# Rotary pair swap by SBUF-to-SBUF transfers, layer-norm statistics by bn_aggr, and most loads issued from ScalarE's queue

### Which function is being tuned?

```python
x = x + _layernorm(attn(_layernorm(x)))        # 16 heads of 8 channels, 32 features
x = x + _layernorm(token_mix_ffn(_layernorm(x)))
x = x + _layernorm(linear_recurrence(_layernorm(x)))
x = x + _layernorm(routed_ffn(_layernorm(x)))  # 8 experts, 2 per token, and a shared one

# attn
q, k, v = split(x @ w_qkv.T)
t1, t2 = t[..., 0::2], t[..., 1::2]            # t is q or k, positions from the second on
re, im = t1 * cos - t2 * sin, t1 * sin + t2 * cos   # interleaved again
phi = exp(sorf(t) - sum(t * t) / 2) / sqrt(32)
out = (q_phi @ (k_phi.T @ v)) / (q_phi @ sum(k_phi)) @ w_out.T
```

### What does the change do?

TensorE computes q and k once. ScalarE copies each from PSUM to SBUF, two DMAs issued by SyncE copy the odd partitions onto the even ones of a second tile and the even onto the odd, and VectorE multiplies the two SBUF tiles and adds them. In the steady rounds VectorE does its rotation of k after chunk 5 and of q after chunk 7 (before: after chunks 3 and 5), and ScalarE's squares move back likewise. The five small operations of an aggregation become four `bn_aggr`, and the root's factors change with them. All loads but the first seven and the second block's are issued by ScalarE, ahead of its first work and after the first weights have landed. Some waits are added for tiles that are shared, the fill and drain rounds are written out, and the order of the rest on each engine stays.

```diff
         def aggregate(dve, stats, m, par, seen, done, b):
-            dve.wait_ge(seen, 4 * b + 1)
-            s = stats[:, par, :, :]
-            dve.tensor_tensor(m[:, par, :, 2], s[:, :, 1], s[:, :, 4], ALU.subtract).then_inc(seen, 1)
-            dve.tensor_tensor(m[:, par, :, 3], s[:, :, 2], s[:, :, 5], ALU.add)
-            dve.tensor_tensor(m[:, par, :, 0], s[:, :, 1], s[:, :, 4], ALU.add)
-            dve.wait_ge(seen, 4 * b + 2)
-            dve.scalar_tensor_tensor(out=m[:, par, :, 4], in0=m[:, par, :, 2], scalar=D / 4.0,
-                                     in1=m[:, par, :, 2], op0=ALU.mult, op1=ALU.mult).then_inc(seen, 2)
-            dve.wait_ge(seen, 4 * b + 4)
-            dve.tensor_tensor(m[:, par, :, 1], m[:, par, :, 3], m[:, par, :, 4], ALU.add).then_inc(done, 1)
+            dve.wait_ge(seen, b + 1)
+            for i in range(TPB):
+                ins = dve.bn_aggr(m[:, par, i, :], stats[:, par, i, :])
+            ins.then_inc(done, 1)
...
         def a_products_pe(pe, b, n):
-            m = 2 - 2 * n
-            plain, swapped = a_banks(b)[1 + n]
+            m = 1 - n
+            k = a_banks(b)[1 + n]
...
-            pe.matmul(banks[swapped][:, :], wqkv_sb[:, (m + 1) * D:(m + 2) * D], xta[:, :],
-                      start=True, stop=True).then_inc(a_qs, 1)
...
         def a_cat_dve(dve, b, n):
...
-            dve.tensor_tensor(rot[:, 0, :], banks[plain][:, :], cst[:, C_COS + pos:C_COS + pos + TB],
+            dve.tensor_tensor(rot[:, :], linear(b, n), cst[:, C_COS + pos:C_COS + pos + TB],
                               ALU.mult).then_inc(a_rot, 1)
-            dve.wait_ge(a_qs, 2 * b + n + 1)
-            dve.tensor_tensor(rot[:, 1, :], banks[swapped][:, :], cst[:, C_SIN + pos:C_SIN + pos + TB],
+            dve.wait_ge(a_swap[n], 2 * 16 * (b + 1))
+            dve.tensor_tensor(swapped[:, n, :], swapped[:, n, :], cst[:, C_SIN + pos:C_SIN + pos + TB],
                               ALU.mult).then_inc(a_rot, 1)
...
+        def a_raw_act(act, b, n):
+            act.wait_ge(a_q, 2 * b + n + 1)
...
+            act.activation(linear(b, n), banks[a_banks(b)[1 + n]][:, :], ACT.Copy).then_inc(a_raw, 1)
+
+        def a_swap_sp(sp, b, n):
+            sp.wait_ge(a_raw, 2 * b + n + 1)
+            after(sp, a_catr, 2 * b + n - 1)
+            sp.dma_start(swapped[0:P:2, n, :], linear(b, n)[1:P:2, :]).then_inc(a_swap[n], 16)
+            sp.dma_start(swapped[1:P:2, n, :], linear(b, n)[0:P:2, :]).then_inc(a_swap[n], 16)
...
         @block.scalar
         def _(act):
+            act.wait_ge(l_consts, 32)
+            act.dma_start(wout_sb[:, :], wout).then_inc(l_attn, 16)
+            load_x(act, 2, NB, l_x[2])
+            for dst, src in ((wr_sb, wr), (wk_sb, wk), (wv_sb, wv), (mu_sb, mu)):
+                act.dma_start(dst[:, :], src).then_inc(l_mix, 16)
+            for dst, src in ((wlb_sb, wlb), (bl_sb, bl), (wc_sb, wc), (dp_sb, dp), (gate_sb, gate)):
+                act.dma_start(dst[:, :], src).then_inc(l_rec, 16)
+            act.dma_start(wstage[:, :], wg).then_inc(l_gate, 16)
+            act.dma_start(wd_sb[:, 0:NJ - 1, :],
+                         wd[0:(NJ - 1) * P, :].rearrange("(j p) d -> p j d", p=P)).then_inc(l_down, 16)
+            act.dma_start(wd_sb[0:LAST, NJ - 1, :], wd[(NJ - 1) * P:HF, :]).then_inc(l_down, 16)
             act.wait_ge(s_prep, 1)
```

More of the change, by code:

```diff
@@ L139, in bank_pe @@
         def bank_pe(pe, k):
-            if k in emptied:
-                after(pe, emptied[k][0], emptied[k][1])
+            for s, n in emptied.get(k, ()):
+                after(pe, s, n)
         def blocks(n):
@@ L206, in stats @@
                 dve.wait_ge(ready, b + 1)
+            after(dve, root_of[id(done)], 4 * (b - 1))
             for i in range(TPB):
@@ L216, in normalise @@
             after(dve, ph.tr, b)
+            if ph is C:
+                after(dve, c_ud, b)
             for i in range(TPB):
@@ L226, in normalise_act @@
             after(act, ph.tr, b)
+            if ph is C:
+                after(act, c_ud, b)
             for i in range(TPB):
@@ L273, in build @@
         den = dx
+        used_dx = []
         ot_sb = sb("ot_sb", [P, TB])
@@ L463, in a_divide_dve @@
             dve.wait_ge(a_od, NG * (b + 1))
-            after(dve, b_xk, blocks(b - LQ + LB + 1))
+            for s, n in used_dx:
+                after(dve, s, n)
+            used_dx[:] = [(a_on, b + 1)]
             dve.reciprocal(den[:, :], banks[0][:, :]).then_inc(a_den, 1)
@@ L571, in b_mix_dve @@
             after(dve, b_xk, b)
-            after(dve, a_on, blocks(b - LB + LQ))
+            for s, n in used_dx:
+                after(dve, s, n)
+            used_dx[:] = [(b_xk, b + 1)]
             dve.tensor_tensor(dx[:, :], xs[:, par, 1:TB + 1], xs[:, par, 0:TB], ALU.subtract).then_inc(b_dx, 1)
@@ L800, in r_scores_dve @@
             dve.wait_ge(r_lg, b + 1)
+            after(dve, x_cexp, b)
             lg = banks[0][:, 0:P].rearrange("p (t e) -> p t e", t=TPB)[:, :, 0:E]
@@ L1015, in _, with fill, steady, drain @@
                              blk(xres, b).rearrange("p (t d) -> p t d", t=TPB)).then_inc(s_out, 16)
+            def fill():
+                a_swap_sp(sp, 0, 0)
+                a_swap_sp(sp, 0, 1)
+                a_swap_sp(sp, 1, 0)
+                a_swap_sp(sp, 1, 1)
+                a_swap_sp(sp, 2, 0)
+                a_swap_sp(sp, 2, 1)
+                a_swap_sp(sp, 3, 0)
+                a_swap_sp(sp, 3, 1)
+                load_up()
+                a_swap_sp(sp, 4, 0)
+                a_swap_sp(sp, 4, 1)
+                a_swap_sp(sp, 5, 0)
+                a_swap_sp(sp, 5, 1)
+            def steady(i):
+                if has(i - 2):
+                    store(i - 2)
+                if has(i + 6):
+                    a_swap_sp(sp, i + 6, 0)
+                    a_swap_sp(sp, i + 6, 1)
+            def drain():
+                store(10)
+                store(11)
+                store(12)
+                store(13)
+                store(14)
+                store(15)
+            together(fill, steady, drain)
             sp.wait_ge(s_out, 16 * NB)
@@ L1534, in _, with fill @@
-            together(pe, fill, steady, drain)
+            def fill():
+                a_front_pe(pe, 0)
+                sorf_map()
+                a_products_pe(pe, 0, 0)
+                a_values_pe(pe, 0)
+                a_products_pe(pe, 0, 1)
+                a_keys_pe(pe, 0)
+                a_state_pe(pe, 0)
+                a_front_pe(pe, 1)
+                a_products_pe(pe, 1, 0)
+                a_values_pe(pe, 1)
+                a_products_pe(pe, 1, 1)
+                a_keys_pe(pe, 1)
+                a_state_pe(pe, 1)
+                a_front_pe(pe, 2)
+                a_query_pe(pe, 0)
+                a_turn_pe(pe, 1)
+                a_products_pe(pe, 2, 0)
+                a_outputs_pe(pe, 0)
+                a_values_pe(pe, 2)
+                a_products_pe(pe, 2, 1)
+                a_out_pe(pe, 0)
+                a_keys_pe(pe, 2)
+                a_state_pe(pe, 2)
+                a_front_pe(pe, 3)
+                a_query_pe(pe, 1)
+                b_front_pe(pe, 0)
+                a_products_pe(pe, 3, 0)
+                a_outputs_pe(pe, 1)
+                a_values_pe(pe, 3)
+                a_products_pe(pe, 3, 1)
+                b_key_pe(pe, 0)
+                a_out_pe(pe, 1)
+                b_in_pe(pe, 0)
+                b_value_pe(pe, 0)
+                a_keys_pe(pe, 3)
+                a_state_pe(pe, 3)
+                a_front_pe(pe, 4)
+                a_query_pe(pe, 2)
+                b_front_pe(pe, 1)
+                a_turn_pe(pe, 3)
+                a_products_pe(pe, 4, 0)
+                c_front_pe(pe, 0)
+                a_outputs_pe(pe, 2)
+                c_in_pe(pe, 0)
+                a_values_pe(pe, 4)
+                a_products_pe(pe, 4, 1)
+                b_key_pe(pe, 1)
+                a_out_pe(pe, 2)
+                b_in_pe(pe, 1)
+                b_value_pe(pe, 1)
+                c_out_pe(pe, 0)
+                a_keys_pe(pe, 4)
+                a_state_pe(pe, 4)
+                a_front_pe(pe, 5)
+                a_query_pe(pe, 3)
+                b_front_pe(pe, 2)
+                a_products_pe(pe, 5, 0)
+                c_front_pe(pe, 1)
+                a_outputs_pe(pe, 3)
+                c_in_pe(pe, 1)
+                a_values_pe(pe, 5)
+                a_products_pe(pe, 5, 1)
+                r_front_pe(pe, 0)
+                b_key_pe(pe, 2)
+                a_out_pe(pe, 3)
+                b_in_pe(pe, 2)
+                b_value_pe(pe, 2)
+                c_out_pe(pe, 1)
+                r_logits_pe(pe, 0)
+                r_turn_pe(pe, 0)
@@ new lines, in steady @@
+            def steady(i):
+                if has(i + 5):
+                    a_keys_pe(pe, i + 5)
+                if has(i - 1):
+                    x_down_pe(pe, i - 1, 12)
+                if has(i + 3):
```

(218 more changed lines are left out.)

1410 lines of the change are left out of this document (696 added, 714 removed).

### What does the profiler show before the change?

One profiled execution on the slowest core, in us unless ns is written; L12 is line 12 of the kernel. 1 busy time (PEld: TensorE's weight loads), 2 busy tenths in 40 slices (PEclk: granted clock), 3 DMA queues, 4 the chain that ended last, 5 costly groups with the idle time before them and its releaser, 6 DMA issues.

```text
span 1013.4 us, 20273 instructions
## 1 busy us (share of the span) xinstructions
PE 894.4 (88%) x7236; PEld 696.7 (69%) x7236; DVE 759.8 (75%) x2303; ACT 509.9 (50%) x1018; POOL 537.1 (53%) x777
## 2 busy tenths in 40 slices
PE   4764756799999999999999999999999898898995
PEld 2433444487777878787878777787878577687885
DVE  3456766788898989898888989898887869374442
ACT  2444433545555656556464655565554545344332
POOL 1123360447383838375664748383737475566444
PEclk9988857699999999999999999999999999999998
DMA  8201000000000000000000000000000000000000
GB/s 238 76 1 37 1 1 1 2 1 2 1 2 12 1 12 1 12 1 12 1 12 1 3 11 2 11 1 12 2 12 1 11 2 11 1 11 1 11 11 21
DMA packets 15572, 14.28 MB, mean 14 GB/s; under 512 B 1392, under 2 KB 13168, under 8 KB 15344
## 3 DMA queue, kind: packets, MB, share of 16 engines
q1 hardware_dynamic: 15472, 12.99, 4.4%
HBM read 8.80 MB, written 4.19 MB: 13 GB/s over the span
## 4 chain that ended last, share of the span: by engine, by line
PE 59%; DVE 13%; POOL 11%; issue 8%; ACT 8%; DMA 1%; POOLq 0%; SPq 0%; ACTq 0%; DVEq 0%
PE bank L912 10%; PE bank L889 4%; POOL wstage L952 3%; PE bank L894 3%; PE bank L896 3%; PE bank L895 3%; PE bank L891 3%; PE bank L890 3%; PE bank L236 3%; PE bank L314 3%; PE bank L318 3%; ACT kphi L497 2%; DVE gu L940 2%; PE bank L384 2%; PE bank L703 2%
## 5 line engine op out<-in xcount | busy, mean ns | idle before, releaser
L952 POOL TENSOR_TENSOR wstage<-gu,cw 128x512 f32<-128x512 f32 x176 | 224.9, 1282 | 228.7 <-DVE gu L940 228.4
L912 PEld LDWEIGHTS bank<-wd_sb,wstage 128*128 128x128 f32 (+1 forms) x1792 | 228.2, 192 | 36.3 <-POOL wstage L952 21.1
L912 PE MATMUL bank<-wd_sb,wstage 128*128 128x128 f32 (+1 forms) x1792 | 239.2, 278 | 7.4 <-POOL wstage L952 7.2
L925 ACT ACTIVATE sil<-bank 128x512 f32<-128x512 f32 (+1 forms) x224 | 132.3, 592 | 194.3 <-PE bank L891 191.6
L940 DVE TENSOR_TENSOR gu<-bank,sil 128x512 f32<-128x512 f32 x176 | 121.2, 689 | 111.2 <-PE bank L896 73.3
L889 PE MATMUL bank<-xh,wg_lo 128*128 128x512 f32 (+1 forms) x224 | 118.5, 529 | 0.0
L894 PE MATMUL bank<-xh,wu_lo 128*128 128x512 f32 (+1 forms) x224 | 89.1, 398 | 8.7 <-ACT sil L925 8.7
L895 PE MATMUL bank<-xl,wu_hi 128*128 128x512 f32 (+1 forms) x224 | 88.8, 397 | 0.0
L896 PE MATMUL bank<-xh,wu_hi 128*128 128x512 f32 (+1 forms) x224 | 88.7, 396 | 0.0
L891 PE MATMUL bank<-xh,wg_hi 128*128 128x512 f32 (+1 forms) x224 | 88.6, 396 | 0.0
L890 PE MATMUL bank<-xl,wg_hi 128*128 128x512 f32 (+1 forms) x224 | 88.6, 395 | 0.0
(11 more groups left out here) (220 smaller groups left out, 1982.0 us busy)
## 6 DMA issues: line engine op xcount, KB each, us to landing
out<-xres SPq DMA_DIRECT2D x16, 256.0 KB, 2.3
cst<-consts SPq DMA_DIRECT2D x1, 1024.0 KB, 7.8
wstage<-wg SPq DMA_DIRECT2D x1, 880.0 KB, 5.1
wstage<-wu SPq DMA_DIRECT2D x1, 880.0 KB, 4.4
wd_sb<-wd SPq DMA_DIRECT2D x1, 832.0 KB, 7.2
xres<-x SPq DMA_DIRECT2D x2, 256.0 KB, 4.4
wqkv_sb<-wqkv SPq DMA_DIRECT2D x1, 320.0 KB, 5.2
cst<-consts SPq DMA_DIRECT2D x1, 102.0 KB, 2.7
```

The costliest lines, as they stand in the source:

```text
L912: ins = pe.matmul(banks[4][:, i * P:(i + 1) * P], src[:, i * P:(i + 1) * P], wd_sb[0:m, j, :], start=(k == 0 and i == 0), stop=True, skip_ ...
L925: act.activation(sil[0:m, k % 2, :], banks[gate_bank(k)][0:m, :], ACT.Silu).then_inc(x_sil, 1)
L952: pool.tensor_tensor(gc[:, k % 3, :], gu[:, j % 2, :], cw[:, par, :], ALU.mult).then_inc(x_gc, 1)
```

### What were the times without the change?

| | |
|---|---|
| time, median of 3 (lowest to highest) | 1018.77 us (1015.07 to 1019.63) |
| profiled execution, its time and its span | 1015.23 us, 1013.4 us |
| PE, DVE, ACT, POOL busy over the span | 894.4, 759.8, 509.9, 537.1 us |
| PE busy from 25 to 150 us and from 150 to 225 us | 79.06 of 125 us, 57.91 of 75 us, granted clock 0.81 and 0.82 |
| PE and DVE busy from 320 to 500 us | 176.37 and 158.65 of 180 us, granted clock 1.00 |
| PE busy from 860 to 930 us and from 930 to 1014 us | 61.60 of 70 us, 72.03 of 84 us |
| chain that ended last | PE 59%, DVE 13%, POOL 11%, issue 8%, ACT 8% |
| DMA issue to landing, store of a block (256 KB) and load of wk (64 KB) | 2.3 us each |

### Did it help?

New time over old: 1.0323, so slower.

| | before | after |
|---|---|---|
| time, median of four executions, us | 1016.98 | 1050.86 |
| lowest to highest, us | 1015.07 to 1019.63 | 1048.24 to 1051.76 |
| profiled execution, its span, us | 1013.4 | 1050.0 |
| granted clock of TensorE, 150 to 225 us | 0.82 | 0.65 |

The kernel became slower: 1.0323 times the time before, with the interval [1.028, 1.0365]. One execution of the kernel after, at 1097.99 us, was disturbed; it counts in the median alone (without it, 1049.96 us). In the stretch of the last line the kernel after stands some 33 to 37 us earlier in its program, by the starts of the fifth to the seventh block.

The account below looks back on a forecast made before the run. TensorE was taken to set the pace in the steady rounds, the chain of waits in the fill. The sum 1018.8 - 17.5 - 3 - 6 + 16 gave about 1008 us, taken as 1007, range 986 to 1024.

Parts of the forecast that it names:

- The start: Start of the kernel: ScalarE issues the load list and normalises only at about 28 us, so the fill starts 16 us later.
- The aggregations: VectorE's statistics: four `bn_aggr` save it some 6 us a round; shortened waits at fill and chunk ends give about 6 us.
- The step that failed first: Fill: twelve swapped products leave, a ScalarE copy, two issues and a 2.3 us landing come; net 3 us gained.
- The step that failed second: Steady rounds: TensorE sets the pace, so twenty swapped products removed, at 0.88 us each, gain about 17.5 us.
- The slower case that was named: Rotations: late transfers stall chunks 0.5 us in each of 32, and the start costs 16 us: 1024 us; slower given 0.21.

### Why was the prediction wrong?

The kernel was predicted to become slightly faster, 1007 us, and became slower, 1050.86 us. The main cause of the loss: the change takes work away and hangs what is left on longer hand-overs between engines that run in order, and three times the instruction that waits stands ahead of something that TensorE needs. At the start that cost 16 us, in the fill 20 us, and in the steady rounds it took back the whole of the saving.

**The start was right.** It was foreseen that ScalarE, when it issues the load list, can normalise the first block only 16 us later. It started at 29.14 us for 11.73, and with the loads moved alone the kernel took 1033.83 us, 1.0161 times the time before [1.0133, 1.019].

**The aggregations were right in size, but not in place.** The sum had 6 us gained, since TensorE is busy in the steady rounds and only shortened waits at the fill and at chunk ends count. With the aggregations changed alone the time was 0.9923 times that of before [0.9898, 0.9948], 8 us less; VectorE lost 82.6 us of busy time, but the steady round became only 0.13 us shorter, as was argued. The fill, though, became 3.2 us longer, and the gain lies in the last 300 us, 7.3 us of it between the stores of the eighth and the twelfth block, for no reason that the prediction gave. That the size fits is in part luck. (The prediction spoke of a round of 46 us; the trace has 55.20.)

**The step that failed first: the fill.** It had twelve swapped products leave, a copy and a transfer come, and a net 3 us gained. Measured: 20.1 us lost between the first and the seventh block. The sum weighed the removed products against the length of the new way to the keys. It did not look at what stands behind the rotation in VectorE's queue: the reciprocal and division of an older block, for whose result TensorE's output projection waits. In the kernel before the rotation began well ahead of that division's input: in one round at 73.38 us, with the input complete at 77.75. Now it waits for ScalarE's copy, in other rounds also up to 2.5 us for the landing, and in the same round begins at 104.28 us, with the input complete at 104.32; the division is held back until 109.56 us. One operation of the rotation is stretched beside a GpSimd subtraction in this round, to 4.03 us, but one was before too, to 3.60; only now it lies wholly in the division's way.

TensorE's wait for the division grew from 5.2 to 17.8 us. That is 12.6 of the 15.9 us by which TensorE's idle time in the fill grew, and a wait of 2.9 us for the reciprocal, which the kernel before does not have, comes with it. The other 4.2 us are busy time, with fewer instructions, at a granted clock of 0.73 for 0.80 from the first to the seventh block.

Two runs show it. With the transfers left out the fill was 10.7 us shorter, so they are about half. With the division merely moved ahead of the rotation in four rounds, transfers and copies as they are, that wait was 1.7 us, the granted clock 0.79, the fill 190.67 us against 190.66 before, and the kernel took 1030.84 us. In that order the longer way to the keys costs about what the removed products give back, and the predicted 3 us of gain are still not there. How much the order would have given the kernel before, whose own wait was 5.2 us, was not measured.

**The step that failed second: the steady rounds.** TensorE was busy 176.37 of 180 us, so it was taken to set the pace, and 0.88 us for each of 20 swapped products, 17.5 us, were taken as gained. The products did go, but nine rounds became 5.4 us longer. A pace-setter without slack passes a saving on only as long as its feeders are ahead, and here they were ahead by less than was saved. TensorE now waits 1.26 us a round for a split on VectorE, which stands behind the moved rotation (one product of it 1.78 us beside GpSimd's, for 0.68) and behind a copy on ScalarE, 0.58 us for the router's logits and 0.3 us more than before for GpSimd's product: 2.2 us of new waits in a round that grew by 0.6 us, so 1.6 us of work had indeed gone. With that split put ahead of the rotation, and that copy behind two smaller ones, the round fell from 55.80 to 54.82 us and the kernel took 1039.47 us; with the first operation of GpSimd's root (the inverse root of each layer norm) given back its cheaper form as well, 54.29 us and 1027.53 us. That is 0.9 us below the 55.20 of before: even then little over half of the 1.6 us reaches the time.

**The slower case that was named was too mild and in the wrong place.** It let VectorE stall 0.5 us in each of 32 rotations for late transfers, for 1024 us. In the steady rounds the transfers are never late: without them the round stays at 55.80 us. They are late in the fill, five times and by up to 2.5 us, and the price is not VectorE's stall but what TensorE waits for behind it.

By the two parts run alone, 1.0161 and 0.9923, the rotation by transfers is left with 1.0323 / (1.0161 x 0.9923) = 1.024 of the time, some 24 us lost. This is worked out and was not run by itself; the reordered runs say that the order in the fill and in the steady rounds accounts for most of it.

### What carries over to other kernels?

When an operation gets a longer way to its operands, look in its engine's queue at what stands behind it and who waits for that, and move the older, ready work ahead: here one swap of two calls, in four rounds, was worth 20 us of the fill. An engine that is 98% busy gains by less work only as far as its feeders' slack reaches, so read for each hand-over how long the operand lay ready before it was used. And a list of loads belongs on a queue that has nothing else to do: moved to ScalarE's it cost 16 us here.

### What did the runs show of the hardware?

- A VectorE operation on two SBUF tiles waits for a GpSimd operation that began first: a product took 4.03 us beside a GpSimd subtraction of 3.93 us, 1.78 us beside a GpSimd product, and 0.68 us alone, while `bn_stats` and `bn_aggr` kept their 278 and 157 ns in the steady rounds. It goes the other way too: the product that began at 588.73 us, 0.16 us ahead of GpSimd's, kept 0.68 us, and GpSimd's took 1.67 us where its like take 1.28. In the fill this is not new with the change, as the rotation's add had two SBUF tiles before (3.60 us beside the subtraction). In the steady rounds it is: there that add took 0.69 us. The Trainium skill ("SBUF — State Buffer", section "Who interferes with whom") says that a VectorE instruction with two SBUF inputs contends with a GpSimd instruction that reads SBUF, and one with at most one such input, outside the two-port modes, does not. The trace agrees.
- TensorE's clock fell after long waits in the fill: behind a wait of 6.55 us the eight matmuls of the output projection took 2.08 us at a granted clock of 0.50 (1.2 GHz, from 113.6 to 115.8 us). With the division moved ahead of the rotation they came without that wait and took 1.16 us at 1.00 (2.4 GHz, from 104.6 to 105.8 us). Such a wait costs more than its length.
- On GpSimd a four-element `tensor_scalar` lets the next operation start 0.32 us later, a `tensor_tensor` of the same size 0.16 us. With the one exchanged for the other in each layer norm's root, in the changed kernel with its steady rounds reordered, the time was 1.0109 times that of the kernel before, where it was 1.0226.
